# Softmax denominators by 64 columns of ones at every step, and first queries moved between two groups of transposes

**Profiler page.** The page is one execution under the profiler, slowest core; times in us unless marked ns, Lnnn a source line. Parts: engine busy times, 40 slices in busy tenths (PEclk is TensorE's granted clock), DMA queues, the critical chain, the costliest instruction groups (busy, mean ns, idle before and its releaser), DMA issues.

```text
span 1902.4 us, 30816 instructions; the slowest of 8 cores (1883.1 to 1902.4 us)
## 1 busy us (share of the span) xinstructions
PE 1770.5 (93%) x10400; PEld 689.4 (36%) x10400; DVE 871.6 (46%) x1039; ACT 1264.0 (66%) x1500; POOL 102.1 (5%) x105
## 2 busy tenths in 40 slices
PE   3699999998889999999999999999999999999998
PEld 2344444432222322223222222222244444444443
DVE  5675877304235343332534444453565182471641
ACT  2565766468889999999999999999941030120210
POOL 1010112100000000000000000000020010200200
PEclk9888899999999999999999999999999999999999
DMA  9964451343142251422423224222240210201101
GB/s 234 248 227 144 156 189 56 125 153 111 45 117 81 61 158 51 125 67 66 140 72 113 76 68 123 90 65 70 68 89 1 78 34 23 89 1 55 35 1 45
DMA packets 85471, 178.23 MB, mean 94 GB/s; under 512 B 37957, under 2 KB 53317, under 8 KB 82506
## 3 DMA queue, kind: packets, MB, share of 16 engines
q1 hardware_dynamic: 68986, 138.51, 24.4%
q0 software_dynamic: 12112, 33.56, 6.3%
q10 hardware_dynamic: 4224, 4.19, 0.7%
HBM read 151.08 MB, written 33.55 MB: 97 GB/s over the span
## 4 chain that ended last, share of the span: by engine, by line
PE 72%; ACT 13%; issue 6%; DVE 4%; DMA 3%; SPq 1%; ACTq 0%; DVEq 0%; POOLq 0%
PE pw L929 12%; ACT owT_sb L530 12%; PE pw L1047 12%; PE pw L1019 12%; PE pw L940 11%; PE pw L952 6%; PE pw L889 5%; PE pw L875 5%; PE pw L1030 3%; PE pw L863 2%; PE pw L979 2%; DMA twb<-wupT 2%; PE pt L843 2%; DVE stat L569 1%; DMA xbuf<-x_rot 1%
## 5 line engine op out<-in xcount | busy, mean ns | idle before, releaser
L530 ACT ACTIVATE owT_sb<-pw 128x1024 bf16<-128x1024 f32 x1024 | 947.1, 1058 | 37.4 <-PE pw L931 36.0
L929 PE MATMUL pw<-owT_sb,hT 64*128 64x512 bf16 x1024 | 390.0, 381 | 56.1 <-ACT owT_sb L530 8.7
L940 PE MATMUL pw<-owT_sb,hT 128*64 128x512 bf16 x1024 | 413.7, 404 | 0.4 <-ACT owT_sb L530 0.4
L942 PE MATMUL pw<-owT_sb,hT 128*64 128x512 bf16 x1024 | 413.7, 404 | 0.0
L931 PE MATMUL pw<-owT_sb,hT 64*128 64x512 bf16 x1024 | 397.0, 388 | 0.0
L1019 PE MATMUL pw<-xf,wup 128*128 128x512 bf16 x1024 | 221.7, 379 | 0.0
L1047 PE MATMUL pw<-wdn,hT 128*128 128x512 fp8e4 x1024 | 221.7, 379 | 0.0
L952 PE MATMUL pw<-owT_sb,ones_bf 128*32 128x512 bf16 x2048 | 205.0, 390 | 11.9 <-DVE denb L717 11.8
L929 PEld LDWEIGHTS pw<-owT_sb,hT 64*128 64x128 bf16 x1024 | 94.4, 92 | 326.9 <-issue 326.5
L940 PEld LDWEIGHTS pw<-owT_sb,hT 128*64 128x64 bf16 x1024 | 108.7, 106 | 233.4 <-issue 233.4
L536 ACT ACTIVATE hT<-pw 128x512 bf16<-128x512 f32 x128 | 76.1, 598 | 135.3 <-PE pw L1019 135.3
(11 more groups left out here) (98 smaller groups left out, 1550.7 us busy)
## 6 DMA issues: line engine op xcount, KB each, us to landing
twb<-wupT SPq DMA_DIRECT2D x64, 512.0 KB, 4.0
twb<-wdnT SPq DMA_DIRECT2D x64, 512.0 KB, 4.3
xbuf<-x_rot SPq DMA_DIRECT2D x15, 2048.0 KB, 12.5
kt_sc<-kst POOLq DMA_DIRECT2D x16, 512.0 KB, 4.0
vp_sc<-vst POOLq DMA_DIRECT2D x16, 512.0 KB, 3.8
xo<-x_rot SPq DMA_DIRECT2D x16, 512.0 KB, 3.8
y<-xo POOLq DMA_DIRECT2D x16, 512.0 KB, 2.9
hT<-kt_sc SPq DMA_DIRECT2D x7, 1024.0 KB, 5.8
```

Source lines behind the costliest of these rows:

```text
L530: s.activation(PTW[n % NPT][:, :], pW[n % 2][:, :], AF.Exp, bias=0.0, scale=SCALE).then_inc(a_e, 1)
L929: t.matmul(pW[n % 2][:, 0:QTS], k_tile[0:64, kc * 128:(kc + 1) * 128], q_tile[0:64, col:col + QTS], start=True, stop=True)
L940: t.matmul(pNum[blk % 2][0:64, 0:QTS], v_tile[:, kc * 128:kc * 128 + 64], PTW[n % NPT][:, 0:QTS], start=(kc == 0), stop=(kc == KVG - 1))
L942: t.matmul(pNum[blk % 2][64:128, 0:QTS], v_tile[:, kc * 128 + 64:kc * 128 + 128], PTW[n % NPT][:, 512:512 + QTS], start=(kc == 0), stop=(k ...
```

**Timings so far.**

| what | us |
|---|---|
| time, median of 3 runs (lowest, highest) | 1899.04 (1896.38, 1902.08) |
| the profiled execution's own time | 1903.98 |
| its span, slowest core; all cores | 1902.4; 1883.1 to 1902.4 |
| PE busy; ACT busy; DVE busy, over the span | 1770.5; 1264.0; 871.6 |
| stretch 0 to 45: PE busy; ACT busy | 13.08; 13.83 |
| stretch 405 to 1387: PE busy; ACT busy | 914.98; 944.59 |
| stretch 1500 to 1902: PE busy; ACT busy | 395.77; 65.92 |

**Reference program.**

```python
# x: (2, 8192, 1024) f32; 16 heads of 64; the keys come from 4096 rows of each batch
xn = layernorm(x)
q  = xn @ q_w.T + q_b
xd = depthwise_conv3(xn, conv_w, stride=2) + conv_b
k, v = xd @ k_w.T + k_b, xd @ v_w.T + v_b
att = softmax(q @ k.T / 8)                       # per head
attn_out = (att @ v) @ out_w.T + out_b
ffn = ternary_linear(gelu(ternary_linear(xn, w_up)), w_down)   # 1024 -> 4096 -> 1024
y = x + attn_out + ffn
```

**Patch.** Every step has two products with 64 columns of ones, one for each head, where every second step had four with 32. Each head's denominator then lies in the 64 partitions that need it, so the f32 product `spread` at the block's end and its waits are gone, and the reciprocal is taken of the copy in SBUF. The first sum of a block is at its step 0, where it was at step 1, and waits there for the copy of the last block's sums. In the front, the first four of the eight output groups of unit 0's queries are projected between the transposes of units 0 and 1; the output bias is no longer spread by PE and copied by DVE, but read by a broadcasting DMA after the attention.

```diff
-    ones_bf = sb("ones_bf", [128, 32], BF16)
-    half_f = sb("half_f", [128, 128], F32)
-    ones_row_f = sb("ones_row_f", [1, 128], F32)
+    ones_bf = sb("ones_bf", [128, 64], BF16)
...
             if u == 2:
                 e.wait_ge(a_hn, 1)
-                e.wait_ge(p_obc, 2)
...
         wait_all(e, at_end)
+        e.dma_start(out=obc[:, :], in_=bass.AP(out_b, 0, [[0, 128], [1, D]])).then_inc(d_obc, 16)
...
             if n >= NPT:
-                s.wait_ge(p_den, (n - NPT) // 2 + 1)
+                s.wait_ge(p_den, n - NPT + 1)
             s.activation(PTW[n % NPT][:, :], pW[n % 2][:, :], AF.Exp, bias=0.0, scale=SCALE).then_inc(a_e, 1)
...
         v.tensor_copy(halo_t[:, :], pT[0][:, 0:G * NOWN]).then_inc(v_halo, 1)
-        v.wait_ge(p_obc, 1)
-        v.tensor_copy(obc[:, 0:512], pG[:, 0:512])
-        v.wait_ge(p_obc, 2)
-        v.tensor_copy(obc[:, 512:1024], pH[:, 0:512]).then_inc(v_obc, 1)
...
-            v.wait_ge(p_den, (blk + 1) * KVG // 2)
-            if blk >= 1:
-                v.wait_ge(p_sum, blk)
+            v.wait_ge(p_den, (blk + 1) * KVG)
             v.tensor_copy(denb[:, :], pDen[:, 0:QTS]).then_inc(v_den, 1)
-            v.wait_ge(p_sum, blk + 1)
-            v.reciprocal(recs[:, :], pSum[:, 0:QTS]).then_inc(v_rcp, 1)
+            v.wait_ge(v_den, blk + 1)
+            v.reciprocal(recs[:, :], denb[:, :]).then_inc(v_rcp, 1)
...
-            t.matmul(pG[:, 0:512], ones_row_f[:, :], ob_row[:, 0:512], start=True, stop=True).then_inc(p_obc, 1)
-            t.matmul(pH[:, 0:512], ones_row_f[:, :], ob_row[:, 512:1024], start=True, stop=True).then_inc(p_obc, 1)
...
                 turn(0)
                 halo_rows()
+                queries(0, range(4))
                 turn(1)
-                queries(0)
+                queries(0, range(4, G))
                 queries(1)
...
-            if kc == 1 and blk >= 1:
+            if kc == 0 and blk >= 1:
                 t.wait_ge(v_den, blk)
-            for quad in range(4):
-                m, hd = n - 1 + quad % 2, quad // 2
-                ins = t.matmul(pDen[quad * 32:quad * 32 + 32, 0:QTS], ones_bf[:, :],
-                               PTW[m % NPT][:, hd * 512:hd * 512 + QTS],
-                               start=(kc == 1), stop=(kc == KVG - 1))
+            for hd in range(2):
+                ins = t.matmul(pDen[hd * 64:hd * 64 + 64, 0:QTS], ones_bf[:, :],
+                               PTW[n % NPT][:, hd * 512:hd * 512 + QTS],
+                               start=(kc == 0), stop=(kc == KVG - 1))
             ins.then_inc(p_den, 1)
...
-        def spread(blk):
-            t.wait_ge(v_den, blk + 1)
-            if 1 <= blk <= NOWN:
-                t.wait_ge(v_b1, blk)
-            if blk >= 1:
-                t.wait_ge(v_rcp, blk)
-            if blk >= 7:
-                t.wait_ge(v_thr, 2 if blk < 15 else 4)
-            t.matmul(pSum[:, 0:QTS], half_f[:, :], denb[:, :], start=True, stop=True).then_inc(p_sum, 1)
...
             values(n)
-            if n % 2 == 1:
-                exp_sums(n)
-            if n % KVG == 2 and n > KVG:
-                spread(n // KVG - 1)
+            exp_sums(n)
```

More of the change, by code:

```diff
@@ L140, in build_nc @@
     scope_f.close()
-    xh, ob_row = xbuf[2][0:NOWN, 0:D], xbuf[2][0:1, D:2 * D]
+    xh = xbuf[2][0:NOWN, 0:D]
     hT = sb("hT", [128, FG * QTS], BF16)
@@ L187, in build_nc @@
     d_x0, d_halo = sems("d_x0", NB), sem("d_halo")
-    v_const, p_obc, v_obc = sem("v_const"), sem("p_obc"), sem("v_obc")
+    v_const, d_obc = sem("v_const"), sem("d_obc")
     v_hst, v_hag, a_hln, a_hrs, v_hnm, a_hn, p_ht, v_halo = (
@@ L204, in build_nc @@
     d_kv, d_q0, d_kv0 = sems("d_kv", 2), sem("d_q0"), sems("d_kv0", NGR)
-    p_qk, a_e, p_av, p_den, p_sum = (sem(n) for n in ("p_qk", "a_e", "p_av", "p_den", "p_sum"))
+    p_qk, a_e, p_av, p_den = (sem(n) for n in ("p_qk", "a_e", "p_av", "p_den"))
     v_raw, v_den, v_rcp, v_num, v_att = (sem(n) for n in ("v_raw", "v_den", "v_rcp", "v_num", "v_att"))
@@ L215, in build_nc @@
     g_xo, p_out, v_base, p_dn, v_y = (sem(n) for n in ("g_xo", "p_out", "v_base", "p_dn", "v_y"))
-    SMALL = 7 * 16
+    SMALL = 6 * 16
     def n_slot(n, slot, of=2):
@@ L231, in build_nc @@
                  + [(d_vst[i], 16 * n_slot(2 * NGR, i, 3)) for i in range(3)])
-    at_end = [(p_av, NBLK * KVG), (p_den, NBLK * KVG // 2), (v_att, NBLK), (p_sum, NBLK), (v_tern, NTERN)]
+    at_end = [(p_av, NBLK * KVG), (p_den, NBLK * KVG), (v_att, NBLK), (v_tern, NTERN)]
     w_pair = (wupT_in, wdnT_in)
@@ L250, in sp_program @@
         e.dma_start(out=xh, in_=x_halo[:, :]).then_inc(d_halo, 16)
-        for vec, t in ((out_b, ob_row), (conv_w, cw_sb), (conv_b, cb_sb), (q_b, qb_sb), (k_b, kb_sb), (v_b, vb_sb)):
+        for vec, t in ((conv_w, cw_sb), (conv_b, cb_sb), (q_b, qb_sb), (k_b, kb_sb), (v_b, vb_sb)):
             e.dma_start(out=t[:, :], in_=vec[:, :]).then_inc(d_small, 16)
@@ L390, in pool_program @@
                 e.wait_ge(d_xo2[j], 16 * (u + 1))
+                if u == 0:
+                    e.wait_ge(d_obc, 16)
                 e.tensor_tensor(xo[j][:, :], xo[j][:, :], obc[:, :], ALU.add).then_inc(g_xo, 1)
@@ L543, in dve_program @@
         v.memset(ones_bf[:, :], 1.0)
[L544 to L547, removed]
         v.memset(ones_bsq[:, :], 1.0)
@@ L820, in halo_rows @@
         def halo_rows():
-            t.wait_ge(d_small, SMALL)
-            t.wait_ge(v_const, 1)
-            t.matmul(pG[:, 0:512], ones_row_f[:, :], ob_row[:, 0:512], start=True, stop=True).then_inc(p_obc, 1)
-            t.matmul(pH[:, 0:512], ones_row_f[:, :], ob_row[:, 512:1024], start=True, stop=True).then_inc(p_obc, 1)
             t.wait_ge(a_hn, 1)
@@ L849, in free_acc, with queries @@
                 t.wait_ge(a_acc, r - 5)
-            elif r == 0:
-                t.wait_ge(v_obc, 1)
-        def queries(u):
+        def queries(u, cols=range(G)):
             n, ul = divmod(u, 2)
             t.wait_ge(v_ev, NB * (u + 1))
-            for og in range(G):
+            for og in cols:
                 if u == 0 and og % 4 == 0:
@@ L958, in threshold @@
             t.wait_ge(v_asum, wi + 1)
-            t.wait_ge(v_rcp, blk)
+            t.wait_ge(v_b1, NOWN)
             t.matmul(pSum[:, 0:1], ones_sq[:, :], asum[:, NTERN + wi:NTERN + wi + 1],
@@ L964, in spread_r1 @@
             t.wait_ge(v_dg, u + 1)
-            t.wait_ge(v_rcp, blk)
+            if u >= 1:
+                t.wait_ge(v_b1, u)
             for j in range(NB):
@@ L994, in pe_program @@
                 threshold(n // KVG // 8, n // KVG)
-        spread(NBLK - 1)
         def free_bank(u, i):
```

**Estimate beforehand.** The prediction took ScalarE's exponentials to bound the attention, with TensorE close behind. Savings of about 18 us in the attention, 3 in the front and 1 at its end made about 22 us: 1877 us, range 1861 to 1906.

**After the run.** New time over old: 0.9974, so close to no change.

The changed kernel takes 1894.7 us (median of 11 runs) against 1899.76 before: a ratio of 0.9974 with a 95% interval of 0.9964 to 0.9984. It is faster by 5 us, where 22 had been forecast.

The account below looks back on a forecast made before the run.

Parts of the forecast that it names:

- 18 us of ScalarE's idle time in the attention: Attention: removing the f32 product while the copy wait keeps about half the idle time gives about 18 of 37 us.
- 3 us in the front: Front: 32 query products, 7 us, move into TensorE's idle 10.81 us; ScalarE and VectorE pace what follows, so 3 us.
- 1 us behind the attention: End of the attention: one product and its wait go, giving 1 us.
- ScalarE's pace: Attention steps: TensorE's step of about 0.88 us stays under ScalarE's 0.925, so ScalarE still sets the steady pace.
- The new sums: Attention steps: sums keep the values' 128*64 shape, so each costs 0.22 us, as in the query projections.
- The rival: Attention sums: unhidden weight loads make each 0.33 us, two steps 1.98 instead of 1.85, about 1928 us; slower 0.22.
- the main source of ScalarE's idle time: Ends of 32 blocks: the f32 product, 1.12 us each, causes most of ScalarE's waits and goes.
- The wait of the first sum for VectorE's copy: Block starts: this wait, 11.8 us before, stays, one step earlier, and keeps about half of the idle time.

**Why the forecast of 22 us was wrong in size.**

The forecast of 22 us was a sum of three terms: 18 us of ScalarE's idle time in the attention, 3 us in the front, and 1 us behind the attention. The first did not come. The change was worth 5 us because it removed one stall per block and put another of about the same size in its place. The f32 product at each block's end went. But the sums of the new block now start at its step 0, and there they must wait until VectorE has copied the last block's sums out of the one PSUM bank that both use. TensorE's waits for that copy grew from 11.8 to 41.3 us, ScalarE's waits for TensorE in the attention from 36.0 to 47.7 us, and the attention did not get shorter (986.6 us before, 987.7 after, medians of the cores). With the first sums moved one step later and nothing else touched, the kernel took 1875.36 us (0.984 of the kernel before); with a second PSUM bank for the sums 1850.76 us (0.974). So the wait is the main cause, and those two runs show it.

Point by point:

- The attention was to go at ScalarE's pace, about 0.92 us a step, as long as TensorE keeps up: right. With a second PSUM bank for the sums ScalarE had 1.1 us of idle time in an attention of 941 us, with all the new products in place.
- The new sums were to cost 0.22 us, since they keep the shape of the value products, and a step of TensorE 0.88 us: right. They start 0.24 us after the value products, and where ScalarE stands idle and so holds nothing back, TensorE's step is 0.87 us. The rival, 0.33 us for each sum and about 1928 us, did not come. The Trainium skill, "TensorEngine Tiling (Array Packing)", Key Properties, says that changing the tiling mode, not just the tile, drains TensorE. By that rule the sums, in the mode of the values, need no drain, and the trace agrees: 0.24 us within the mode, 0.31 to 0.34 us where it changes.
- The f32 product was taken for the main source of ScalarE's idle time, worth about 18 us with some wait for the copy left: right for the product as such. With it alone taken out of the kernel before (the adding of the partial sums is left out), and the first sum left at step 1, ScalarE's waits for TensorE fell from 38.7 to 20.0 us in the median of the cores, the attention by 22.5 us and the time by 31 us (0.9837).
- The wait of the first sum for VectorE's copy, 11.8 us before, was expected to stay "one step earlier than before" and to keep about half of the idle time. This is the step that failed. The 11.8 us came from only five of the 31 boundaries, those where VectorE was very late. At the others the copy, which ends about 1.9 us after the block's last value product starts, was just in time for a sum at step 1, and 0.70 us too late for one at step 0. So an earlier use did not keep the old wait; it made one at every boundary. From 640 us on there are 24 of them, 17.0 us, and ScalarE then idles 17.0 us, where it had waited 14.6 with the f32 product. TensorE's own step of 0.87 us leaves slack against 0.92, but it cannot work ahead with it: the scores of a step wait for the exponential two steps earlier. So 0.62 us of a stop of 0.70 us come out as idle time of ScalarE at most boundaries, and 0.90 us at every fourth.
- The front was to give 3 us: it gave nothing that can be measured. The attention part of the change with the old front has the same ratio as the whole change, 0.9974. The moved query products do fill TensorE's gap, and on the core shown the first key product starts 4.5 us earlier, but the first exponentials do not: 383.4 to 390.6 us, against 385.5 to 390.8 with the old front and the same attention. What takes the lead away was not followed.
- The seam behind the attention was to give 1 us. The feed-forward network's first product now starts 0.56 us after the last value product instead of 3.16, so it gave 2.6, and on every core the stretch from the last exponential to the end is at least 2.5 us shorter. That is about half of the measured 5 us, and it comes with the attention part alone. The rest is not settled. In the one profile of the kernel before, the cores start their attention at 385 to 404 us. The four late ones, from 394 us on, had a granted clock of 0.80 to 0.82 between 95 and 200 us, the other four 0.93 to 0.95; so those late starts tell nothing of the change.

**What to carry to other kernels.**

Before an accumulation is started earlier in a loop, work out when the copy that frees its bank ends, against the new first use; a wait that hardly shows at one step can appear at every boundary one step earlier. When an instruction is removed that had taken a PSUM bank, the freed bank can be worth more than the instruction: here the f32 product alone, taken out, gave 0.984, and the second bank took the change from 0.997 to 0.974. An engine with 5% of slack fed its neighbour without loss as long as nothing stopped it, but could not store that slack, and passed 0.62 us or more of each stop of 0.70 us on.

**What the runs showed of the hardware.**

- Products on the two column halves of TensorE with new weights follow others of the same shape after 0.24 us; the weights (0.11 us) load while the earlier products stream (load at 899.41 us, values from 899.39, sums from 899.63). Where the shape changes, the loads come only just before their products (at 904.45 us for both load and scores, with the sums before them at 904.14), and starts are 0.31 to 0.34 us apart where nothing else holds them.
- In the changed kernel, waits of TensorE of up to 6.7 us lie between 400 and 640 us, and its granted clock there is 0.95 in the mean, a part of it at 1.2 GHz and the rest at 2.4. After a wait of 4.00 us, between 462 and 466 us, it was 0.50, and the exponentials started 1.54 us apart instead of 0.92. With a second PSUM bank for the sums the waits are gone and the clock is 1.00 in the same stretch. By ScalarE's short idle times behind the long ones, an estimated 4.9 of the 30.6 us that it gains there are the clock's.
